# The hidden product of a graph network's last stage, made inside the second collecting

## The edit

The hidden product leaves the groups of the last stage. The turned parts of a block now stay on chip, in four slots (two pairs of blocks), and `hidden(pe, pair, f, part)` makes the hidden features of a pair with 256 columns (two blocks), 12 matmuls for each f, in two parts of six. In the collecting one part stands behind the sums of a step: parts 0 to 3 of pair it-2 at steps 12 to 15 of body it, the others at steps 0 to 11 of the next body. ACT applies bias and Relu (`take_hidden`) into one of two buffers, SP stores it to DRAM (`store_h`, `hidden_rows`). The last stage loads the hidden rows by block (`load_h`, 512 KB, four buffers); ACT makes the high part of a block in one pass of 1024 columns, POOL the low part; the residual and twice enc are made by block and by pair. The products of pair 7 from f = 5 and of pair 8 follow right behind the collecting, those of pair 9 behind the results of blocks 1 and 3. The low part of the turned rows is now made by PE (`less_high_part`: minus the high part, added in PSUM) and ACT, but for the last three blocks. W1 and W2 have room of their own, the value ring keeps its 16 slots, W1 is loaded after the first steps, and the loops of the second collecting are written out.

```diff
+            def hidden(pe, pair, f, part):
+                n = FC * pair + f
+                if part == 0:
+                    if n == 0:
+                        pe.wait_ge(w_lo, KC)
+                    if f == 0:
+                        pe.wait_ge(lo_ready, 2 * pair + 3)
+                    if n >= 2:
+                        pe.wait_ge(h_taken, n - 1)
+                pair_at = slice(2 * (pair % 2), 2 * (pair % 2) + 2)
+                chunks = range(part * KC // 2, (part + 1) * KC // 2)
+                last = split_product(nc, h_ps[f % 2].rearrange("p (u n) -> p u n", u=2), lambda i: w1[0][:, i, f * P:(f + 1) * P],
+                                     lambda i: w1[1][:, i, f * P:(f + 1) * P], lambda i: xt[:, pair_at, 0, i, :],
+                                     lambda i: xt[:, pair_at, 1, i, :], chunks, part == 0, part == 1)
+                if part == 1:
+                    last.then_inc(h_product, 1)
+            def take_hidden(act, pair, f):
+                n = FC * pair + f
+                act.wait_ge(h_product, n + 1)
+                if n >= 2:
+                    act.wait_ge(h_stored[n % 2], 16 * (n // 2))
+                nc.scalar.activation(h_out[:, n % 2, :], h_ps[f % 2], ACT.Relu, bias=b1[:, f:f + 1]).then_inc(h_taken, 1)
+            def store_h(sp, pair, f):
+                ...
+                sp.wait_ge(h_taken, pair * FC + (f + 1))
+                sp.dma_start(k.h_d[rows_at, f * P:(f + 1) * P].rearrange("(b p) n -> p b n", p=P),
+                             h_out[:, f % 2, :].rearrange("p (b n) -> p b n", b=2)).then_inc(h_stored[f % 2], 16)
...
 (SP, every half of the second collecting)
-                        store_xt(half - (READY + 2), turn % 2)
+                        if hidden_out:
+                            store_h(sp, pair, 4 * (turn % 2))
                         store_n(half - (READY + 1))
+                        if hidden_out:
+                            store_h(sp, pair, 4 * (turn % 2) + 1)
+                            store_h(sp, pair, 4 * (turn % 2) + 2)
                         load_skip(half - (READY - 1))
+                        if hidden_out:
+                            store_h(sp, pair, 4 * (turn % 2) + 3)
...
 (PE, behind the sums of step s of body it)
+                        if not more:
+                            pair, part = (it - 2, s - 12) if s >= 12 else (it - 3, s + 4)
+                            if pair >= 0:
+                                hidden(pe, pair, part // 2, part % 2)
...
+                def less_high_part(j, u):
+                    pe.wait_ge(hi_ready, j + 1)
+                    nc.tensor.matmul(xt_ps, minus_ident[:], flat_xt(u, 0), start=False, stop=True, skip_group_check=True).then_inc(less_high, 1)
...
 (PE, after the collecting)
-                    with pe.Fori(2, LOOPS) as it:
+                    for it in range(2, LOOPS):
                         body(it, (True, True), (False, False))
                     body(LOOPS, (True,), (False,), LAST_STEPS)
-                    mlp.tensor(pe, lambda n: turn(BLOCKS - 3 + n))
+                    late = [(BLOCKS // 2 - 3, f) for f in range(5, FC)] + [(BLOCKS // 2 - 2, f) for f in range(FC)]
+                    for n, (pair, f) in enumerate(late):
+                        for part in range(2):
+                            hidden(pe, pair, f, part)
+                        ...
+                    mlp.tensor(pe)
...
 (ACT, in step s of body it)
+                        if not more and s % 2 == 0 and it >= 3:
+                            take_hidden(act, it - 3, s // 2)
...
 (last stage: PE)
+            pe.wait_ge(h_high, b + 1)
             for f in range(FC):
+                for n in range(2):
+                    nc.tensor.matmul(z_ps[b % 2], h_hi[part][:, f, :], w2[n][:, f, :], start=f == 0 and n == 0, stop=False)
+            pe.wait_ge(h_split, b + 1)
+            for f in range(FC):
+                last = nc.tensor.matmul(z_ps[b % 2], h_lo[part][:, f, :], w2[0][:, f, :], start=False, stop=f == FC - 1)
             last.then_inc(z_product, 1)
+        for b in range(BLOCKS):
+            result(b)
+            if b in (1, 3):
+                for f in range(2 * b - 2, 2 * b + 2):
+                    for part in range(2):
+                        c.hidden(pe, BLOCKS // 2 - 1, f, part)
 (last stage: POOL)
+        for b in range(BLOCKS):
+            h_low(b)
+            ...
+            residual(b)
 (last stage: ACT)
+        high(0)
+        high(1)
+        for pair in range(BLOCKS // 2):
+            high(2 * pair + 2)
+            high(2 * pair + 3)
+            ...
+            root()
+            ...
+            root()
 (last stage: SP)
+        load_y(sp, 1)
+        for pair in range(BLOCKS // 2):
+            for m in (2 * pair + H_RAWS, 2 * pair + H_RAWS + 1):
+                if m < BLOCKS:
+                    load_h(sp, m)
+            ...
+            if pair + 2 < BLOCKS // 2:
+                load_enc(sp, pair + 2)
+            for m in (2 * pair, 2 * pair + 1):
+                store(sp, m)
+            ...
```

More of the change, by code:

```diff
@@ L81 @@
 ZS = 4
+H_RAWS, H_PARTS = 4, 3
 BIG = 1e30
@@ L854, in gather_rows @@
             gather_half(turns * times + turn, turn, times)
-    with pool.Fori(unrolled, halves // turns) as it:
-        for turn in range(turns):
-            gather_half(turns * it + turn, turn, it)
+    if unrolled < halves // turns:
+        with pool.Fori(unrolled, halves // turns) as it:
+            for turn in range(turns):
+                gather_half(turns * it + turn, turn, it)
     for turn in range(halves % turns):
@@ new lines, in high @@
+        def high(b):
+            if b >= BLOCKS:
+                return
+            act.wait_ge(h_in[b % H_RAWS], 16 * (b // H_RAWS + 1))
+            if b == 0:
+                act.wait_ge(*c.all_added)
+            if b >= H_PARTS:
+                act.wait_ge(z_product, b - H_PARTS + 1)
+            nc.scalar.activation(flat_h(h_hi[b % H_PARTS]), flat_h(h_raw[b % H_RAWS]), ACT.Copy).then_inc(h_high, 1)
+        high(0)
[3 more added lines that the diff above has]
+            high(2 * pair + 3)
+            if pair < 2:
+                for f in range(4 * pair, 4 * pair + 2):
+                    c.take_hidden(act, BLOCKS // 2 - 1, f)
+            root()
+            if pair < 2:
+                for f in range(4 * pair + 2, 4 * pair + 4):
+                    c.take_hidden(act, BLOCKS // 2 - 1, f)
+            root()
@@ L1527, in soften_collect @@
             others = [early.enter_context(nc.sbuf_tensor(f"coll{layer}_others{i}", [P, SLOTS], BF16)) for i in range(2)]
+        if not more:
+            with ExitStack() as early:
+                h_parts = [early.enter_context(nc.sbuf_tensor(f"mlp_h_{part}", [P, H_PARTS, FC, P], F32R)) for part in ("hi", "lo")]
         hot = ph.sb("hot", [P, HOTS, HOT_STEPS * TPS, P])
@@ L1834, in _ @@
-                    store_xt(BLOCKS - 2, 0)
+                    sp.wait_ge(order_known, 1)
+                    for half in range(16, HALVES - 1):
+                        norms_in(half, half)
+                    pair = BLOCKS // 2 - 3
+                    store_h(sp, pair, 0)
+                    store_n(BLOCKS - 3)
+                    store_h(sp, pair, 1)
+                    sp.wait_ge(ev_dve, weighed_by(STEPS - 13))
+                    for m in range(H_RAWS):
+                        mlp.load_h(sp, m)
@@ L1835, in _ @@
+                    sp.wait_ge(x_ready, BLOCKS)
+                    mlp.load_y(sp, 0)
+                    for i in range(2):
+                        mlp.load_enc(sp, i)
+                    store_h(sp, pair + 1, 0)
                     store_n(BLOCKS - 1)
-                    store_xt(BLOCKS - 1, 1)
+                    for f in range(1, FC):
+                        store_h(sp, pair + 1, f)
                     mlp.sync(sp)
@@ L2165, in body @@
                             add(it, s + 1, owners[at])
-                        if not more and blocks[h] and at == 5:
-                            dve.wait_ge(y_steps, 2 * it + h - READY + 1)
                         if at == 5 and not last:
@@ L2385, in _, with parts_of_w2 @@
+                    body(LOOPS, (True,), none, False, LAST_STEPS, (True,), (True,))
+                    j = BLOCKS - 1
+                    late = BLOCKS // 2 - 3
+                    def parts_of_w2(*numbers):
+                        for f in numbers:
+                            mlp.w2_high(act, f)
+                    take_hidden(act, late, 3)
+                    parts_of_w2(0)
+                    take_hidden(act, late, 4)
+                    high_part(j - 2, (j - 2) % 4)
                     root(j - 1)
@@ L2400, in _ @@
+                    high_part(j, j % 4)
+                    for f in range(2, FC):
+                        take_hidden(act, late + 1, f)
+                        if f < FC - 2:
+                            parts_of_w2(f + 2)
+                    mlp.scalar(act)
                 else:
```

455 lines of the change are left out of this document (208 added, 247 removed).

## The program it belongs to

```
for l in range(2):
    q, k, v = x @ Wq[l] + bq[l], x @ Wk[l] + bk[l], x @ Wv[l] + bv[l]
    a = (q[dst] * k[src]).sum(-1) / 8                    # per head
    alpha = softmax of a over the edges with the same dst
    agg = segment_sum(alpha * v[src], dst)
    x = agg + (x @ Ws[l] + bs[l]) + enc                  # enc: the input rows
x = layer_norm(x) * ln_g + ln_b
x = relu(x @ W1 + b1) @ W2 + b2 + x                      # W1: 512 x 1024, W2: 1024 x 512
x = layer_norm(x) * ln_g + ln_b
out = layernorm(enc + x + enc)
```

## Baseline

| what | us |
|---|---|
| median of 3 runs | 2627.51 (2626.74 to 2629.74) |
| the profiled execution's own time | 2645.13 |
| its span, first to last instruction | 2643.2 |
| second collecting, 1861.6 to 2397.3 | 535.7 |
| last stage, 2397.3 to the end | 245.9 |
| PE busy over the span | 1994.5 (75%) |
| DVE busy over the span | 1810.0 (68%) |

### One profiled run, no edit

One profiled execution on the slowest core, in us unless ns is written; L12 is line 12 of the kernel. 1 busy time (PEld: TensorE's weight loads), 2 busy tenths in 40 slices (PEclk: granted clock), 3 DMA queues, 4 the chain that ended last, 5 costly groups with the idle time before them and its releaser, 6 DMA issues. The chain is left out here.

```text
span 2643.2 us, 33161 instructions
## 1 busy us (share of the span) xinstructions
PE 1994.5 (75%) x7437; PEld 1493.8 (57%) x7438; DVE 1810.0 (68%) x2309; ACT 884.1 (33%) x2257; POOL 1405.6 (53%) x1407
## 2 busy tenths in 40 slices
PE   7777787885577777778777887883576767668997
PEld 5555555553455656657555555652455545457786
DVE  7577777786866656667577777777576867565535
ACT  3122222221434434343222222222344644443221
POOL 2355555565656555551655555556555455554351
PEclk9899889887779888889789888886788988889999
DMA  7777777776656665663777777775656566765331
GB/s 278 263 211 232 218 222 225 232 219 213 197 171 210 186 194 187 183 197 105 254 214 239 208 228 232 218 222 183 192 163 199 166 193 197 233 206 180 97 111 46
DMA packets 225524, 523.65 MB, mean 198 GB/s; under 512 B 39707, under 2 KB 81563, under 8 KB 225446
## 3 DMA queue, kind: packets, MB, share of 16 engines
q0 software_dynamic: 106624, 349.00, 44.6%
q1 hardware_dynamic: 115942, 168.54, 19.1%
q10 hardware_dynamic: 2880, 5.24, 0.6%
HBM read 446.94 MB, written 75.39 MB: 198 GB/s over the span
## 5 line engine op out<-in xcount | busy, mean ns | idle before, releaser
L1946 PE MATMUL coll_banks<-coll_ev,coll_hot 128*128 128x260 f32 x2656 | 734.2, 431 | 295.1 <-DVE all_work L2067 193.8
L850 POOL DMA_INDIRECT v_ring<-v_rows,coll_index x624 | 609.8, 977 | 473.4 <-DVE coll_ev L2053 276.3
L850 POOL DMA_INDIRECT all_work<-k_rows,all_work x664 | 631.4, 951 | 430.5 <-issue 229.2
L1946 PEld LDWEIGHTS coll_banks<-coll_ev,coll_hot 128*128 128x128 f32 x2656 | 554.8, 215 | 446.3 <-issue 302.9
L1061 PE MATMUL score_q_ps<-score_q,score_hot 128*128 x1328 | 433.8, 455 | 236.8 <-DVE all_work L1089 118.8
L1089 DVE TENSOR_TENSOR all_work<-score_q_ps,all_work 128x1024 f32<-128x1024 f32 x332 | 404.9, 1221 | 274.5 <-DMA keys_bias_k<-in_bk 103.5
L2067 DVE TENSOR_TENSOR all_work<-all_work,coll_banks 128x520 f32 x354 | 244.8, 691 | 343.7 <-remote 225.9
L1061 PEld LDWEIGHTS score_q_ps<-score_q,score_hot 128*128 128x128 f32 x1328 | 276.0, 217 | 353.4 <-issue 300.1
L2053 DVE TENSOR_TENSOR coll_ev<-v_ring,coll_banks 128x1024 f32<-128x1024 f32 x328 | 397.4, 1212 | 3.2 <-DVE coll_banks L2039 1.0
L1094 DVE TENSOR_REDUCE graph_edge<-all_work 128x1024 f32 (+1 forms) x332 | 397.7, 1208 | 0.0
L1168 ACT ACTIVATE score_hot<-score_local,all_iota_col 128x512 fp32r<-128x512 uint8 x166 | 119.9, 723 | 746.0 <-DVE all_work L1089 475.2
(11 more groups left out here) (322 smaller groups left out, 2302.7 us busy)
## 6 DMA issues: line engine op xcount, KB each, us to landing
score_xt<-x_turned SPq DMA_DIRECT2D x42, 512.0 KB
x_turned<-coll_xt SPq DMA_DIRECT2D x40, 512.0 KB
all_work<-k_rows,all_work POOLq DMA_INDIRECT x664
score_local<-local_dst SPq DMA_DIRECT2D x166, 64.0 KB
x_turned<-keys_xt SPq DMA_DIRECT2D x20, 512.0 KB
score_skip<-in_x SPq DMA_DIRECT2D x40, 256.0 KB
v_rows<-score_v_out SPq DMA_DIRECT2D x40, 256.0 KB
skip_rows<-score_skip SPq DMA_DIRECT2D x40, 256.0 KB
```

The lines of the kernel that those rows point to most:

```text
L850: nc.gpsimd.indirect_dma_start(rows(turn, times, s)[:, t, :], None, table, at).then_inc(arrived(turn, times, s), 16)
L1946: last = nc.tensor.matmul(sums[sum_slots[u]][:, part, :], m, ev[:, s % EVS, t, part * AGG // 2:(part + 1) * AGG // 2], start=s == 0 or t = ...
```

## Forecast, written ahead of the run

It took PE to bound the last stage, and DVE-paced steps alternating with unexplained pauses the collecting. Last stage -65 us and collecting +33 gave -32, with the profiled run's excess carried over 2595 us (forecast case 2577 to 2612; overall 2545 to 2655).

## Measured

The edit saved 0.78% of the run time.

The changed kernel takes 2609.34 us (median of 11 runs), the kernel before 2627.51 us; the ratio is 0.9922 (95% interval 0.9897 to 0.9947), that is 20.5 us less (14 to 27). The forecast was 2595 us. In the two profiled executions the span falls from 2643.2 to 2628.3 us: 2.3 us are lost ahead of the second collecting, 21.3 in it, and 38.5 are gained behind it.

What follows compares the result with a forecast made beforehand.

Steps and rivals of the forecast that it cites:

- the last stage gained 38.5 us instead of 65: Last stage: without most W1 products it ends 180.5 us after the collecting instead of 245.9, 65 us less (51 to 87).
- The price of 256 columns: W1 matmuls on PE: 0.117 us for 256 columns (bounds 0.115 and 0.22), so 0.70 us a group of six.
- The collecting, +33 us: Second collecting: groups make PE slowest in a step, 0.27 us times 122, 33 us longer (0 to 98).
- the swallowed groups: Rival on the collecting: groups fit into PE's idle time, collecting stays at 536 us, kernel 2562 us; chance 0.27.
- PE did not become the bound: Rival on the collecting: PE becomes its bound, collecting grows by 98 us, kernel 2660 us; chance 0.20.
- First W2 matmul at T+22 (16 to 28): Start of the last stage: late W1 products take 22 us from T, the end of the collecting, before W2's first matmul.
- Both signs that had been named against this step: Late W1 products: idle ACT before Relu on the stores, or first W2 matmul later than T+28, would show the forecast wrong.
- Blocks 0 to 5 in 44 us: Last stage after the late products: W2 work of blocks 0 to 5 with further W1 products, done by T+66.
- Pairs of 14.0 us: Last seven pairs: DVE's two-operand passes, 4.1 us, end to end with POOL's 9.9, 14.0 us a pair (10.9 to 16).
- The rival of a bad handing over: Rival on the last stage: DVE, POOL and ACT wait in turn, 18 us a pair, kernel 2623 us; chance 0.11.
- The tail from the last take to the end: End of the last stage: final norms, contention and last store after the last take, reckoned at 16.5 us.

Runs made afterwards that it cites:

- e2: Changed kernel with each of the collecting's 122 groups of six W1 matmuls made twice; ratio 0.9999 to the kernel before, collecting 567.9 us.
- e3: Kernel before with only the second collecting's loops on PE, DVE and ACT written out; ratio 0.9969 to the kernel before, collecting 525.0 us.
- e1: Changed kernel with one matmul instead of six in each of the collecting's 122 groups; ratio 0.9833 to the kernel before, collecting 533.1 us.
- e6: Changed kernel with SP's y and enc loads moved between and behind the late hidden-row stores; first W2 matmul 35.3 us after the collecting's last sum.
- e5: Changed kernel with ACT's copies of W2's parts moved later in ACT's order; first W2 matmul 42.1 us after the collecting's last sum.
- e9: Changed kernel with W2 loaded earlier, by POOL instead of SP's queue; first W2 matmul 36.8 us after the collecting's last sum.
- e4: Changed kernel with the last stage's rows that DVE normalises held in PSUM instead of SBUF; ratio 0.9804 to the kernel before, pair 11.5 us.

## Afterwards

### Why the prediction came out as it did

The sign, the mechanism and the order of the terms held. The gain came out at 20.5 us by the ratio instead of 32 (by the medians the sum was 14 us too low), from two errors that partly cancel: the last stage gained 38.5 us instead of 65, and all that lies ahead of it lost 18 (38.5 less 20.5) instead of 33. So that the sum lies no further off is in part luck.

**The price of 256 columns: right.** PE alone on L167 in the last stage, four products (the stretch's length, then PE's busy time and count):

```profile
2472.70:2478.30 5.60, 5.60 (x48) 5.60 (x47) 1.00 0.29 97
```

48 in 5.60 us are 117 ns each, and six 0.70 us at the full clock. The estimate that the prediction takes from the Trainium skill (TensorE: Matmul & The Clock Gate, Back-to-back issue gap), 109 ns, is 7% below.

**The collecting, +33 us: right in sign, too large.** Measured +21 in the profiled pair; by whole times +18 for all ahead of T. Three parts of that step did not hold. It divided by the 0.87 of the kernel before, as if the clock were a constant; it was 0.91, and 0.87 to 0.96 as PE had less or more to do. It took a group to lengthen its step to what PE needs at that clock: without "remote" waits a step with a group was to go from 2.55 to 2.82 us, and so the mean of all 166 to 2.75, but that is (557.0 - 124.7)/166 = 2.60, and 2.79 only in e2. And the written-out loops, put at a little, gave some 8 us back (e3; 1 to 15). The groups alone cost some 30 us ahead of T by e1 (25 for five sixths of them, to some 11), which is near the 33; how much each of the three parts makes of the rest is not shown. Of the rivals on this stretch, the swallowed groups were right for some two thirds of the groups' time but not for all of it (e1), and PE did not become the bound even at double the groups (e2). One reading of the rows was loose, though nothing rests on it: the 8.09 us are DVE's idle time before that add, which came 6.2 us after PE's sums (2086.90 to 2093.10).

**First W2 matmul at T+22 (16 to 28): wrong, T+40.5.** This is the largest miss, 18.5 us. The step named SP's y and enc loads and the two buffers, yet sized them as an allowance of 6 us; the stall behind SP's eight issues is 8.6 us (e6 took 5.3 of it back). W2's load was not in the sum: the change moved it from 132 to 4.3 us ahead of T, and the hidden rows' stores stand behind it there (e2, e5, e9). Both signs that had been named against this step, idle ACT before Relu on the stores and a first W2 matmul later than T+28, are in the trace.

**Blocks 0 to 5 in 44 us: right.** The second take of pair 2 comes 45.2 us after the first W2 matmul.

**Pairs of 14.0 us: right in mechanism, too small.** 15.65 us in the steady ones, 10.3 us in seven. The step laid DVE's 4.1 us and POOL's 9.9 end to end and let the rest of DVE's work lie beside POOL. But the two engines alternate pass by pass, and DVE's chain is in order: with its passes alone 10.2 us, it grows by (4.39 - 1.41) + (3.47 - 1.41) + 0.4 = 5.4 us to 15.65, while POOL waits 3.5 us a pair for ACT's high part, which stands in ACT's order behind the pair's second root, and that root waits 10.7 us for DVE's moments. What bounds the pair is the slowed engine's whole chain, not the shared resource's sum. The rival of a bad handing over, at 18 us, had this order of ACT right, but it is not what bounds the pair: with the same order of hands, e4's pair takes 11.5.

The tail from the last take to the end was 13.4 us, 3.1 less than the 16.5 reckoned (T+180.5 less T+66 and seven pairs of 14.0). The misses of the last stage add up: 18.5 + 1.2 + 10.3 - 3.1 = 26.9 us, all that lies between T+180.5 and T+207.4.

What stays open is the pause itself: "remote" waits of 96 to 134 us a collecting in every trace, before and after, and no run here took them away.

### What to carry to other kernels

When work leaves the bound engine, cost the stage as if that work were free and ask which chain then runs without a gap; here it was DVE's, slowed by POOL through a second SBUF operand, and moving that operand to free PSUM banks was worth 28.2 us of the last stage, where the whole change had gained 20.5. A store that frees a buffer should not be issued right behind a bulk load or behind loads that nobody needs yet: list what lies ahead of it, in bytes as well as in issues, and see where a change moves those loads. And take the clock that a stretch was granted as a result of its work, not as a factor that stays when the work changes.

### What the runs showed of the hardware

- The granted clock of the collecting was 0.87, 0.91 and 0.96 on the mean with PE busy for 385, 441 and 503 us (e1, changed, e2, which differ in PE's groups alone): more work, more of it at 2.4 GHz.
- A 128 KB store issued 3.8 us behind a 2 MB load on one queue freed its buffer 9.9 us after its issue (e5), and one issued 6.7 us behind it after 5.6 us (e2). With the load issued by POOL 25.7 us ahead of the store, the Relu came 3.8 us after the store (e9).
- DVE's passes with one operand in PSUM ran at full pace beside POOL (1.42 us for two); the last pass, with one input, became slower from PSUM, 1.53 us for two instead of 1.00 from SBUF.
